# First expert products ahead of the last z, gates made beside the next ones, and gates copied from PSUM tile by tile

**Trace summary.** One profiled execution on the slowest core, in us unless ns is written; L12 is line 12 of the kernel. 1 busy time (PEld: TensorE's weight loads), 2 busy tenths in 40 slices (PEclk: granted clock), 3 DMA queues, 4 the chain that ended last, 5 costly groups with the idle time before them and its releaser, 6 DMA issues.

```text
span 1204.4 us, 76185 instructions
## 1 busy us (share of the span) xinstructions
PE 1137.7 (94%) x34490; PEld 789.5 (66%) x34490; DVE 684.7 (57%) x3223; ACT 474.0 (39%) x1677; POOL 239.7 (20%) x584
## 2 busy tenths in 40 slices
PE   4999999999999999999999999999999999979998
PEld 2667677676677667767677667667767767644443
DVE  4455555555455555555555555555545555439998
ACT  1333333333333333333333333333333333329887
POOL 1011111111111111111111111111111111018997
PEclk9999999999999999999999999999999999979999
DMA  5000000000000000000000000000000000001222
GB/s 225 5 14 13 13 12 13 13 14 11 13 14 13 11 13 13 13 12 13 13 14 13 11 14 13 10 14 13 14 11 13 13 13 11 8 22 45 71 77 73
DMA packets 25459, 28.15 MB, mean 23 GB/s; under 512 B 3248, under 2 KB 20016, under 8 KB 24624
## 3 DMA queue, kind: packets, MB, share of 16 engines
q1 hardware_dynamic: 24416, 21.84, 5.6%
q10 hardware_dynamic: 720, 1.44, 0.3%
HBM read 19.08 MB, written 4.19 MB: 19 GB/s over the span
## 4 chain that ended last, share of the span: by engine, by line
PE 85%; DVE 6%; ACT 4%; issue 3%; DMA 1%; POOL 0%; SPq 0%; POOLq 0%; DVEq 0%
PE bank L753 23%; PE bank L778 19%; PE bank L879 9%; PE bank L733 9%; PE bank L771 8%; PE bank L722 5%; PE bank L725 4%; ACT tg L409 4%; DVE masked L528 3%; DVE aw L541 2%; PE bank L793 1%; PE bank L786 1%; PE bank L742 1%; DMA xa<-in_x_tbd 1%; PE bank L761 1%
## 5 line engine op out<-in xcount | busy, mean ns | idle before, releaser
L778 PE MATMUL bank<-vals,aw 128*2 128x128 f32 (+3 forms) x8192 | 298.7, 273 | 1.4 <-issue 1.4
L753 PE MATMUL bank<-keys,hT 128*8 128x154 f32 (+3 forms) x8192 | 292.0, 294 | 0.0
L753 PEld LDWEIGHTS bank<-keys,hT 128*8 128x8 f32 (+3 forms) x8192 | 202.0, 88 | 60.3 <-DVE hT L548 0.2
L778 PEld LDWEIGHTS bank<-vals,aw 128*8 128x8 f32 (+3 forms) x8192 | 203.2, 88 | 5.8 <-issue 3.6
L404 ACT ACTIVATE expo<-masked,neg_max 128x154 f32<-128x154 f32 x256 | 108.6, 424 | 202.3 <-DVE neg_max L528 202.3
L418 ACT ACTIVATE ctx_attn<-bank,bo 128x32 f32<-128x32 f32 x256 | 73.5, 287 | 279.7 <-PE bank L786 272.1
L557 DVE TENSOR_SCALAR vs<-bank,rden 128x128 f32<-128x128 f32 x256 | 89.9, 351 | 112.0 <-PE bank L778 95.8
L541 DVE TENSOR_TENSOR aw<-bank,cst 128x64 f32<-128x64 f32 x256 | 57.5, 225 | 134.4 <-PE bank L764 134.2
L528 DVE CUSTOM_DVE_ANT_0 masked<-bank,cst 128x154 f32<-128x154 f32 x256 | 81.6, 319 | 75.9 <-PE bank L753 69.8
L326 POOL TENSOR_SCALAR ve<-mv 128x1 f32<-128x1 f32 x64 | 14.2, 221 | 517.6 <-DVE mv L471 517.6
L733 PE MATMUL bank<-wg,ctx_attn 128*32 128x128 f32 x2032 | 112.4, 284 | 4.3 <-issue 1.5
(11 more groups left out here) (101 smaller groups left out, 1629.6 us busy)
## 6 DMA issues: line engine op xcount, KB each, us to landing
ctx_attn<-in_ctx_dup SPq DMA_DIRECT2D x4, 1024.0 KB, 12.6
xb<-in_x_tbd SPq DMA_DIRECT2D x64, 64.0 KB, 1.8
xo<-in_x_tbd SPq DMA_DIRECT2D x16, 256.0 KB, 2.7
out<-res SPq DMA_DIRECT2D x16, 256.0 KB, 2.0
xa<-in_x_tbd SPq DMA_DIRECT2D x63, 64.0 KB, 1.8
wf<-in_w_gates ACTq DMA_DIRECT2D x1, 832.0 KB, 12.0
ew<-in_expert_w SPq DMA_DIRECT2D x1, 512.0 KB, 15.2
bi<-in_b_ih ACTq DMA_DIRECT2D x1, 256.0 KB, 3.6
```

Source lines behind the costliest of these rows:

```text
L753: last = mm(ps_row[g][rows_of(j, width), :], pair_of(hT[g], j * NP + i, i), keys[:, g * J * NP + j * NP + i, :], start=(i == NP - 1), stop ...
L778: last = mm(ps_val[g][rows_of(j, width), :], pair_of(aw[g], j * NP + i, i), vals[:, g * J * NP + j * NP + i, :], start=False, stop=(i == 0 ...
```

**Starting point.**

| what | value |
|---|---|
| time, median of 3 | 1194.89 us (1193.18 to 1196.22) |
| profiled execution, its own time | 1206.15 us |
| span of the profile | 1204.4 us |
| TensorE matmul (PE), weight load (PEld) | 1137.7 us (94%), 789.5 us (66%) |
| VectorE (DVE) | 684.7 us (57%) |
| ScalarE (ACT) | 474.0 us (39%) |
| GpSimd (POOL) | 239.7 us (20%) |

**Computes.**

```python
# 1: recurrence over t, on layernorm(x)
gates = [x_t, attn] @ W_ih.T + b_ih + h @ W_hh.T + b_hh      # i, f, g, o
c = sigmoid(f) * c + sigmoid(i) * tanh(g);  h = sigmoid(o) * tanh(c)
alpha = softmax((h @ Wq.T) . context);  ctx = alpha . context
attn = tanh([ctx, h] @ Wout.T + b_out)
x = x + all attn                                             # called y below
# 2: experts, on z = layernorm(y)
logits = mean over t of z @ gate_w.T + gate_b                # (64, 8)
gates = softmax(logits, all but the top 2 masked out)
out = y + sum over e of gates[b, e] * gelu(z @ expert_w[e].T + expert_b[e])
```

**Patch.** Of the first two expert products, the columns of 126 of the 128 steps are made ahead of the last z's transpose; the columns of the last two steps and two further products come behind the gate product. The pooling takes the last z in a product of its own, which accumulates on that of `zsum`, and GpSimd's last addition to `zsum` is left out. The diagonal of the gates and its spread are made in two parts, the first for the first tile's 4 batch rows, the second for the other 60. The copy of all gates to SBUF is gone: each tile's gates are copied from PSUM. GpSimd's wait for that copy is gone with it.

```diff
--- before.py
+++ after.py
@@ -171,7 +171,6 @@
         gs = sb("gs", [B, 1], F32)
         gr = sb("gr", [B, 1], F32)
         gd = sb("gd", [B, B, E], F32)
-        gates = sb("gates", [128, B, E], F32)
         gl = sb("gl", [128, 4, T], F32)
         tile_gates = sb("tile_gates", [128, 2, FG, E], F32)
         gated = sb("gated", [128, 2, T], F32)
@@ -332,9 +331,10 @@
                 pool.tensor_scalar(ve2[:, :], mv2[:, 1:2], EPS, None, ALU.add).then_inc(s_yv, 1)
                 pool.wait_ge(s_yv, n + 1)
                 pool.tensor_tensor(rs2[:, :], ve2[:, :], mhalf[:, :], ALU.pow).then_inc(s_ys, 1)
-                pool.wait_ge(s_z, n + 1)
-                pool.wait_ge(s_zs, n + 1)
-                pool.tensor_tensor(zsum[:, :], zsum[:, :], z[:, :], ALU.add).then_inc(s_zs, 1)
+                if n + 1 < STEPS2:
+                    pool.wait_ge(s_z, n + 1)
+                    pool.wait_ge(s_zs, n + 1)
+                    pool.tensor_tensor(zsum[:, :], zsum[:, :], z[:, :], ALU.add).then_inc(s_zs, 1)
 
             rstd1(0)
             for g in range(G):
@@ -345,8 +345,6 @@
                 if n + 3 < STEPS2:
                     rstd1(n + 3)
                 rstd2(n)
-
-            pool.wait_ge(s_gv, 5)
 
             for n in range(FTILES):
                 for e in range(E):
@@ -628,15 +626,17 @@
             dve.wait_ge(s_gv2, 5)
             dve.tensor_scalar(ge[:, :], gk[:, :], gr[:, 0:1], None, ALU.mult).then_inc(s_gv2, 1)
             dve.wait_ge(s_gv2, 6)
-            dve.tensor_tensor(gd[:, :, :], ge[:, :].unsqueeze(1).to_broadcast([B, B, E]),
-                              cst[0:B, C_ID:C_ID + B].unsqueeze(2).to_broadcast([B, B, E]), ALU.mult)\
-                .then_inc(s_gv, 1)
-            dve.wait_ge(s_gt, 3)
-            dve.tensor_copy(gates[:, :, :], bank[5][:, :].rearrange("p (b e) -> p b e", e=E)).then_inc(s_gv, 1)
-            dve.wait_ge(s_gv, 5)
+            def own_gates(rows):
+
+                count = rows.stop - rows.start
+                dve.tensor_tensor(gd[:, rows, :], ge[:, :].unsqueeze(1).to_broadcast([B, count, E]),
+                                  cst[0:B, C_ID + rows.start:C_ID + rows.stop].unsqueeze(2).to_broadcast([B, count, E]),
+                                  ALU.mult).then_inc(s_gv, 1)
 
             def copy_gates(n):
-                dve.tensor_copy(tile_gates[:, n % 2, :, :], gates[:, n * FG:(n + 1) * FG, :]).then_inc(s_fc, 1)
+                dve.wait_ge(s_gt, 3 if n == 0 else 4)
+                dve.tensor_copy(tile_gates[:, n % 2, :, :].rearrange("p b e -> p (b e)"),
+                                bank[5][:, n * FG * E:(n + 1) * FG * E]).then_inc(s_fc, 1)
 
             def add_expert(n, e):
                 k = n * E + e
@@ -663,6 +663,8 @@
                 dve.tensor_tensor(res[:, n % 2, :, :], bank[6 + n % 2][:, :].rearrange("p (b d) -> p b d", b=FG),
                                   xo[:, n % 2, :, :], ALU.add).then_inc(s_fr, 1)
 
+            own_gates(slice(0, FG))
+            own_gates(slice(FG, B))
             copy_gates(0)
             for n in range(FTILES):
                 for e in range(E):
@@ -850,16 +852,29 @@
             transpose_z(STEPS2 - 2, STEPS2 - 1)
             transpose_attn(TURNS - 1, 1)
             transpose_y(STEPS2 - 1, STEPS2 - 1)
+
+            def expert(k, steps=slice(0, T), signal=True):
+                n, e = divmod(k, E)
+                if k >= 4:
+                    pe.wait_ge(s_fv, (k - 3) * FV)
+                done = mm(bank[k % 4][:, :].rearrange("p (b t) -> p b t", b=FG)[:, :, steps], ew[:, e, :],
+                          zT[:, n * FG:(n + 1) * FG, steps], start=True, stop=True)
+                if signal:
+                    done.then_inc(s_fp, 1)
+
+
+            pe.wait_ge(s_ew, 64)
+            pe.wait_ge(s_zc, STEPS2 - 1)
+            for k in range(2):
+                expert(k, slice(0, T - U), False)
             transpose_z(STEPS2 - 1, STEPS2)
 
-            pe.wait_ge(s_zs, STEPS2 + 1)
-            pe.wait_ge(s_ew, 64)
-            mm(bank[4][:, 0:B], zsum[:, :], fold, start=True, stop=True).then_inc(s_gt, 1)
+
+            pe.wait_ge(s_zs, STEPS2)
+            mm(bank[4][:, 0:B], zsum[:, :], fold, start=True, stop=False)
+            mm(bank[4][:, 0:B], z[:, :], fold, start=False, stop=True).then_inc(s_gt, 1)
             pe.wait_ge(s_gv, 1)
             mm(bank[4][0:B, B:B + E], pooled[:, :], gw[:, :], start=True, stop=True).then_inc(s_gt, 1)
-            pe.wait_ge(s_gv, 4)
-            mm(bank[5][:, :], onesf[:, :], gd[:, :, :].rearrange("p b e -> p (b e)"), start=True, stop=True)\
-                .then_inc(s_gt, 1)
             pe.wait_ge(s_zc, STEPS2)
 
             def tile_back(n):
@@ -871,16 +886,25 @@
                     last = pe.transpose(bank[6 + n % 2][:, q * 128:(q + 1) * 128], acc[:, n % 2, q, :], ident)
                 last.then_inc(s_fT, 1)
 
-            for n in range(FTILES):
-                for e in range(E):
-                    k = n * E + e
-                    if k >= 4:
-                        pe.wait_ge(s_fv, (k - 3) * FV)
-                    pe.matmul(bank[k % 4][:, :], ew[:, e, :],
-                              zT[:, n * FG:(n + 1) * FG, :].rearrange("p b t -> p (b t)"),
-                              start=True, stop=True).then_inc(s_fp, 1)
-                    if e == 6 and n >= 1:
-                        tile_back(n - 1)
+            def spread_gates(rows, of_vector):
+
+                pe.wait_ge(s_gv, of_vector)
+                mm(bank[5][:, E * rows.start:E * rows.stop], onesf[:, :],
+                   gd[:, rows, :].rearrange("p b e -> p (b e)"), start=True, stop=True).then_inc(s_gt, 1)
+
+
+            for k in range(2):
+                expert(k, slice(T - U, T))
+            for k in range(2, 4):
+                expert(k)
+            spread_gates(slice(0, FG), 4)
+
+            pe.wait_ge(s_fc, 1)
+            spread_gates(slice(FG, B), 5)
+            for k in range(4, FTILES * E):
+                expert(k)
+                if k % E == 6 and k >= E:
+                    tile_back(k // E - 1)
             tile_back(FTILES - 1)
```

**Estimate beforehand.** VectorE was taken to pace the expert stage, its first addition bound by ScalarE's table load after the change. Gains of 4.4 + 0.6 less 0.5 gave 4.5 us, so 1190.4 us, range 1188.5 to 1192.8.

**After the run.** Faster: a run takes 0.55% less time than it did.

| | before | after |
|---|---|---|
| time, median of 12 each | 1194.68 us (1189.85 to 1197.78) | 1187.8 us (1183.8 to 1192.66) |
| ratio | 1 | 0.9945, 95% interval 0.9924 to 0.9966 |
| span of the profile | 1204.4 us | 1184.3 us |
| last y transpose starts | 1071.32 us | 1056.87 us |
| head: from there to VectorE's first expert addition | 11.96 us | 6.97 us |

The profiled execution of the kernel before took 1206.15 us, longer than any of the 12 in the table, that of the changed kernel 1186.06 us, within its 12: profiled executions are not always the longer ones. So the spans can't be compared whole.

A forecast was written before the change was run, and what follows sets the result against it.

The forecast's parts named there:

- 4.4 us from ScalarE's Gelu table load: Before the expert stage: the load ends at 1078.02, so additions can start near 1078.9 instead of 1083.28, 4.4 us earlier.
- 0.6 us from the clock: Ahead of the expert stage: with the clock held high, the pooling and gate products get some 0.6 us shorter.
- hold the granted clock at 1.00: TensorE around the last z: early products fill its idle time, four passes near 0.43 us ending by 1073.4.
- The prediction's other case: Clock falls anyway: passes of 0.85 us push z back 1.1 us; 2 us gained, 1192.9; within 0.3% had chance 0.29.
- the 0.5 us to be given back: An added pooling product and sixteen gate copies reading PSUM were estimated to cost 0.5 us of the gain.
- the step that only the start of the stage moves: Expert stage: VectorE sets the pace from its first addition, so the sum is how much earlier that starts.
- the further 1.9 us: Expert stage: VectorE's idle time ahead of the tile-opening additions, beside 0.3 us ahead of 336 others.
- The low end of 1188.5 us: Whole kernel: the fastest time in the predicted range of 1188.5 to 1192.8 us.
- a shorter diagonal and copy: Gates before the first addition: the large copy (0.69 us) leaves the path, the diagonal (0.68 us) shrinks to one tile's.

**Why the prediction was right in its mechanism and too small in its sum.**

The main cause of the measured gain is that VectorE, which sets the pace of the expert stage, starts its first addition 5.0 us sooner after the recurrence: 6.97 us after the start of the last y transpose instead of 11.96, and 6.98 us in a second trace of the changed kernel. Another 0.69 us comes from the first tile (6.80 us instead of 7.49); 0.03 us is lost behind it. Together the tail from that transpose to the end shrinks from 133.08 to 127.43 us.

- **The start of the first addition.** The prediction took 4.4 us from ScalarE's Gelu table load, which would bound the start, and 0.6 us from the clock: 5.0 together, and 4.99 measured. Both terms came out: the table load starts 0.59 us sooner after the y transpose, and the first addition follows it 4.40 us sooner. The first Gelu does start 0.01 us behind the table load, and the first addition 0.03 us behind that Gelu's end.
- **The clock.** It was forecast that the early products would hold the granted clock at 1.00 (2.4 GHz) where it had fallen to 0.50 (1.2 GHz), and it held in both traces. With no product ahead of the last z, TensorE was busy for 0.30 of 2.00 us, the clock fell, eight passes took 5.87 us, and the head was 11.15 us: of the 4.99 us only 0.8 were left. The Trainium skill ("TensorE: Matmul & The Clock Gate", "What's actually happening") names the two levels and says that recent activity decides between them; the traces agree, with passes of 512 columns near 0.43 us at one and 0.85 us at the other.
- **The clock's share.** The 0.6 us named for it was only what it adds ahead of the table load; inside the 4.4 us it was hidden. With the work of the changed kernel imitated by throwaway products, with the changed pooling and all products made again behind the spread, the tail was 3.0 us shorter than before, 0.16 of it from the pooling. So about half of the gain, some 2.85 of 5.65 us, is the clock, and the order of the work is 2.6 us. These shares come from one trace. The prediction's other case, 2 us gained if the clock fell, priced the clock at 2.5 us of its 4.5.
- **What failed: the 0.5 us to be given back, and the step that only the start of the stage moves.** An added pooling product and sixteen gate copies from PSUM were to cost 0.5 us. The copies took 181 ns at the median from PSUM and 171 ns from SBUF, 0.16 us in sixteen, and the pooling with its second product became 0.16 us shorter at an equal clock, not longer. In its place the stage gained 0.65 us (from the first addition to the start of the last result 117.19 us instead of 117.84). The sum took VectorE as the pace from its first addition on, since it sat idle for only 0.3 us ahead of 336 additions (the further 1.9 us that it named lie ahead of the first addition itself). In the first tile it was TensorE, which had made the first products at 0.50: VectorE waited 0.26 us for the second product and took 5.16 us for the next 18 additions, 0.86 us a product, and after the change 4.75 us, 0.79 us a product. With throwaway products that held the clock at 1.00 and every product made again behind the spread, these additions took 4.74 us, so the loss was the clock's. With these two steps mended the sum is 5.65 us and not 4.5.
- **The range.** The medians differ by 6.9 us (ratio 0.9945, interval 0.9924 to 0.9966, so 4.1 to 9.1 us), and in a second comparison by 5.4 us, with the same ratio of 0.9945 (0.9925 to 0.9965). The traces account for 5.65 us. The rest, about 1 us, lies within the interval and is left unexplained: the recurrence ended at 1071.32 and 1061.83 us in two traces of the kernel before, and at 1056.87 and 1070.85 us in two of the changed kernel, and the kernel before against itself gave 0.997 (0.9941 to 0.9999). The low end of 1188.5 us left no room for a median that moves by some us; 1187.8 us lay 0.7 us below it. With 5.65 us the forecast would have been 1189.2 us, inside the range, so what is left of the miss is no larger than that scatter.
- **The split of the gates** was forecast as a shorter diagonal and copy. With diagonal, spread and copy in one piece again, the head was 1.6 us longer, and the first tile 1.5 us longer as well: TensorE ran out of free banks, idled (busy 0.20 of 2.00 us), and its clock fell when the fifth product was due. So in this one trace the split also guards the clock.

**What to carry to other kernels.**

Where one engine sets the pace to the end, a change ahead of it is worth what it moves that engine's start (here 4.99 us), plus what it moves the fill of the buffers behind that start (here 0.69 us); look at the first tile as well, by its length and not by idle time alone, since overlapping instructions can start late without a gap. Work put into a short idle stretch of TensorE pays twice if the clock falls there: once as work moved, once at the full clock until the clock would have come back (here some 9 us), and a part of the change that only looks like a latency (here the split of the gates) can decide whether the clock holds. Where runs scatter by more than the change is worth, compare the same stretch in the traces, from one event that both kernels have to the end.

**What the runs showed that was not expected.**

- Filling the idle stretch was not enough by itself. With the old pooling TensorE was busy for 0.93 of the 2.00 us around z's transpose, and the clock fell to 0.63 and 0.52 in the next two stretches, although TensorE was then busy throughout; with the changed pooling the same throwaway work kept 1.00. There is one trace of each, so whether it always goes so stays open.
- The recurrence, the same code in every run, ended anywhere from 1056.87 to 1071.32 us, 1.4% apart. The chain of waits from 100 to 1050 us has a part of it under "issue", time in which TensorE waited for nothing that the profile shows: 2.7% of the chain in the trace that ended at 1056.87 and 3.3% in those that ended at 1070.85 and 1071.32, some 6 of the 14 us. Another part is the clock: in four of the eight traces, that of the kernel before at 1071.32 among them, it fell to 0.60 or lower somewhere between 24 and 28 us, and there the first y transpose started at 57.7 to 58.3 us instead of 56.6 to 56.9; in the same trace of the kernel before it fell to 0.50 again at 1064 us, where the 64 products with the keys took 3.96 us instead of 2.27. So some 3 of the 14 us between it and the earliest trace are the clock's. The rest is open, and no run tried to find its cause.
- A copy of 32 columns from PSUM took VectorE 181 ns, and 171 ns from SBUF: keeping the gates in PSUM costs next to nothing.
